# Mixture-of-experts layer behind graph attention: a narrower wait of each tile's add, and a feed-forward loop of 24 tiles a turn

## The diff under test

`tab_first` is made of other numbers. After batch 27 of 32, VectorE takes from `base` how many tiles of each expert hold a row of those batches (rounded up, `mid[:, 0]`), and how many tiles of the next expert hold nothing else (rounded down, `mid[:, 1]`). A tile of an expert that holds only rows of the first 27 batches waits for the first `mid[:, 0]` tiles of the expert before; the others wait for all of it, as before. Behind the last expert, the surplus tiles wait for the first `mid[:, 0]` tiles of that expert. The table now takes two products on TensorE into another bank (`psR`) and comes later in VectorE's order. The loop over the tiles has 24 tiles a turn in 5 turns in place of 8 tiles in 15 turns.

```diff
@@ -32,6 +32,8 @@
 ADJ_EPS = 1e-6
 PARTS = 3
 PAD_ROWS = 16 * P
+MID = 27
+RINGS = 3
 
 
 PRODUCTS = (3, 2, 1)
@@ -225,11 +227,20 @@
         cnt_i = sb("cnt_i", [E, E], I32)
         cnt_t = sb("cnt_t", [E, E], I32)
         ntile = sb("ntile", [E, E])
-        masks = sb("masks", [E, 2, E])
+        masks = sb("masks", [E, 3, E])
         masked = sb("masked", [E, 2, E])
         cols = sb("cols", [E, 2])
         iota_t = sb("iota_t", [E, NTILES])
         past = sb("past", [E, NTILES])
+        mid_i = sb("mid_i", [E, 2, E], I32)
+        mid_t = sb("mid_t", [E, 2, E], I32)
+        mid_n = sb("mid_n", [E, 2, E])
+        mid_m = sb("mid_m", [E, 2, E])
+        mid = sb("mid", [E, 2])
+        beyond = sb("beyond", [E, 1])
+        late_at = sb("late_at", [E, 1])
+        late_n = sb("late_n", [E, 1])
+        late = sb("late", [E, NTILES])
         tep = sb("tep", [1, 4 * WORDS + 3])
         ta = sb("ta", [1, NTILES])
         tb = sb("tb", [1, NTILES])
@@ -307,6 +318,8 @@
         s_sur = sem("s_sur")
         s_past = sem("s_past")
         s_tt = sem("s_tt")
+        s_late_n = sem("s_late_n")
+        s_tw = sem("s_tw")
         s_row = sem("s_row")
         s_tab = sem("s_tab")
 
@@ -366,7 +379,20 @@
 
 
         def tiles(eng, body, chains=()):
-            pipeline(eng, body, -2, 8, NTILES // 8 - 2, 8, NTILES + 1, chains)
+            turns, step = (NTILES - 16) // (8 * RINGS), 8 * RINGS
+            assert 16 + turns * step == NTILES
+            for t in range(-2, 8):
+                body(t, t // 8, t % 8)
+            with eng.Fori(0, turns) as it:
+                for chain, per in chains:
+                    chain.enter(it, per * RINGS)
+                for k in range(RINGS):
+                    for u in range(8):
+                        body(it * step + (8 + 8 * k + u), it * RINGS + (k + 1), u)
+            for chain, per in chains:
+                chain.leave(turns)
+            for t in range(8 + turns * step, NTILES + 1):
+                body(t, t // 8, t % 8)
 
         def use(i, par, off):
 
@@ -516,7 +542,12 @@
                 for par in range(2):
                     link.count(g.iota(rows[:, par, :, :, D].bitcast(I32), pattern=[[P, NC], [0, SLOTS]],
                                       base=(par - 2) * N, channel_multiplier=1))
+                link.count(g.memset(beyond[:, :], float(NTILES)))
                 link(g.memset(masks[:, :, :], 1.0))
+                link.count(g.affine_select(out=beyond[:, :], in_=beyond[:, :], compare_op=ALU.is_ge, fill=0.0,
+                                           base=1 - E, pattern=[[0, 1]], channel_multiplier=1))
+                link.count(g.affine_select(out=masks[:, 2, :], in_=masks[:, 2, :], compare_op=ALU.is_equal, fill=0.0,
+                                           base=1, pattern=[[-1, E]], channel_multiplier=1))
                 link.count(g.affine_select(out=masks[:, 0, :], in_=masks[:, 0, :], compare_op=ALU.is_ge, fill=0.0,
                                            base=0, pattern=[[-1, E]], channel_multiplier=1))
                 link.count(g.affine_select(out=masks[:, 1, :], in_=masks[:, 1, :], compare_op=ALU.is_equal, fill=0.0,
@@ -842,8 +873,23 @@
                         link.count(v.reciprocal(rows[:, q2, :, 0, D + 1:D + 2], den2[:, :].unsqueeze(2)))
                     if isinstance(b, int) and b == -3 and m == GR - 1:
                         small_weights()
+                    if isinstance(b, int) and b == MID + 1 and m == GR - 1:
+
+                        dve.wait_ge(s_rin, MID)
+                        middle()
                     if isinstance(b, int) and b == 0 and m == 0:
                         dve.wait_ge(s_late, 1)
+
+            def middle():
+
+                for k, add in enumerate((P - 1, 0)):
+                    link.count(v.scalar_tensor_tensor(out=mid_i[:, k, :], in0=base[0:E, :], scalar=float(add),
+                                                      in1=ebase[0:E, :], op0=ALU.add, op1=ALU.subtract))
+                link.after()
+                link(v.tensor_scalar(mid_t[:, :, :], mid_i[:, :, :], 7, None, ALU.arith_shift_right))
+                link(v.tensor_copy(mid_n[:, :, :], mid_t[:, :, :]))
+                link(v.tensor_tensor(mid_m[:, :, :], masks[:, 1:3, :], mid_n[:, :, :], ALU.mult))
+                link.count(v.tensor_reduce(mid[:, :], mid_m[:, :, :], AX.X, ALU.add))
 
             batches(dve, body, [(link, 2 * 16)])
 
@@ -855,12 +901,16 @@
                                         op0=ALU.add, op1=ALU.subtract))
             link(v.tensor_scalar(cnt_t[:, :], cnt_i[:, :], 7, None, ALU.arith_shift_right))
             link(v.tensor_copy(ntile[:, :], cnt_t[:, :]))
-            link(v.tensor_tensor(masked[:, :, :], masks[:, :, :], ntile[:, :].unsqueeze(1).broadcast_to([E, 2, E]),
+            link(v.tensor_tensor(masked[:, :, :], masks[:, 0:2, :], ntile[:, :].unsqueeze(1).broadcast_to([E, 2, E]),
                                  ALU.mult))
             link(v.tensor_reduce(cols[:, :], masked[:, :, :], AX.X, ALU.add))
             v.tensor_scalar(past[:, :], iota_t[:, :], cols[:, 0:1], None, ALU.is_ge).then_inc(s_past, 1)
             link.count(v.memset(tep[:, :], 0.0))
             link.count(v.memset(packf[:, :], 0.0))
+            link(v.tensor_scalar(late_at[:, :], cols[:, 0:1], mid[:, 1:2], beyond[:, 0:1], ALU.add, ALU.add))
+            link.count(v.tensor_tensor(late_n[:, :], cols[:, 1:2], mid[:, 0:1], ALU.subtract))
+            v.tensor_scalar(late[:, :], iota_t[:, :], late_at[:, 0:1], None, ALU.is_ge).then_inc(s_late_n, 1)
+            link.after()
 
             te, tw = psX[0:1, 0:NTILES], psX[0:1, N:N + NTILES]
             dve.wait_ge(s_tt, 1)
@@ -868,11 +918,12 @@
             link(v.tensor_scalar(tb[:, :], te, float(CAP), None, ALU.mult))
             v.scalar_tensor_tensor(out=tab_row[:, :], in0=ta[:, :], scalar=float(P), in1=tb[:, :],
                                    op0=ALU.mult, op1=ALU.add).then_inc(s_row, 1)
-            link.count(v.tensor_scalar(tab_first[:, :], tw, 1.0, None, ALU.add))
             link(v.tensor_scalar(tep[:, 5:NTILES + 5], te, float(E - 1), None, ALU.min))
             for k in range(7):
                 link(v.scalar_tensor_tensor(out=packf[:, :], in0=tep[:, k:k + 4 * WORDS - 3:4], scalar=float(E ** k),
                                             in1=packf[:, :], op0=ALU.mult, op1=ALU.add))
+            dve.wait_ge(s_tw, 1)
+            link(v.tensor_scalar(tab_first[:, :], psR[0:1, 0:NTILES], 1.0, None, ALU.add))
             v.tensor_copy(tab_e[:, :], packf[:, :]).then_inc(s_tab, 1)
 
             dve.wait_ge(s_b, DMA * (E + 1))
@@ -1050,6 +1101,10 @@
             pe.wait_ge(s_gin, NB)
             t_.matmul(psX[0:1, 0:NTILES], masks[:, 0, 0:1], past[:, :], start=True, stop=True)
             t_.matmul(psX[0:1, N:N + NTILES], cols[:, 1:2], past[:, :], start=True, stop=True).then_inc(s_tt, 1)
+            pe.wait_ge(s_rin, NB)
+            pe.wait_ge(s_late_n, 1)
+            t_.matmul(psR[0:1, 0:NTILES], mid[:, 0:1], past[:, :], start=True, stop=False)
+            t_.matmul(psR[0:1, 0:NTILES], late_n[:, :], late[:, :], start=False, stop=True).then_inc(s_tw, 1)
             pe.wait_ge(s_wl, DMA * 2 * E)
             pe.wait_ge(s_tab, 1)
```

## The program it belongs to

```python
# x: (32, 256, 128), adj: (32, 256, 256); 8192 tokens; 8 heads, 8 experts, 2 experts a token
def _L0_ffn_ref(x, Wg, bg, W1, b1, W2, b2):
    gate_scores = jnp.einsum('bsd,ed->bse', x, Wg) + bg
    topk_scores, topk_idx = jax.lax.top_k(gate_scores, K)        # K = 2
    topk_probs = jax.nn.softmax(topk_scores, axis=-1)
    combine = jnp.sum(topk_probs[..., None] * jax.nn.one_hot(topk_idx, E, dtype=x.dtype), axis=-2)
    out = jnp.zeros_like(x)
    for e in range(E):                                           # E = 8
        h = jax.nn.relu(jnp.einsum('bsd,hd->bsh', x, W1[e]) + b1[e])   # 128 -> 512
        y = jnp.einsum('bsh,dh->bsd', h, W2[e]) + b2[e]                # 512 -> 128
        out = out + combine[..., e:e + 1] * y
    return out

x = x + _L0_gnn_ref(_layernorm(x, axis=-1), adj, ...)   # attention, scores + log(adj + 1e-6)
x = x + _L0_ffn_ref(_layernorm(x, axis=-1), ...)
```

## Where the time went without the edit

| | |
|---|---|
| time, median of 3 | 783.54 us |
| time of the profiled execution | 781.89 us |
| its span | 780.2 us |
| TensorE (PE) busy | 678.1 us, 87% |
| VectorE (DVE) busy | 590.9 us, 76% |
| ScalarE (ACT) busy | 554.4 us, 71% |
| GpSimd (POOL) busy | 569.9 us, 73% |
| indirect adds to the output (L592) | 136, 1.556 us each |
| last store of token rows by GpSimd (L543), start | 485.06 us |

### One profiled run, no edit

One profiled execution on the slowest core, in us unless ns is written; L12 is line 12 of the kernel. 1 busy time (PEld: TensorE's weight loads), 2 busy tenths in 40 slices (PEclk: granted clock), 3 DMA queues, 4 the chain that ended last, 5 costly groups with the idle time before them and its releaser, 6 DMA issues.

```text
span 780.2 us, 28677 instructions
## 1 busy us (share of the span) xinstructions
PE 678.1 (87%) x7057; PEld 587.0 (75%) x7058; DVE 590.9 (76%) x1916; ACT 554.4 (71%) x1507; POOL 569.9 (73%) x707
## 2 busy tenths in 40 slices
PE   3589889898998989898898983799999999999993
PEld 1467777776776777677676752799999999999993
DVE  1479999999999999999999984365666566565552
ACT  3468788787878878788887761577777677677761
POOL 5645878788787878878787645376877878778685
PEclk9999999999999999999999995799999999999997
DMA  2867756464655646455564822254545545445453
GB/s 57 205 166 180 195 142 163 121 168 124 152 143 139 164 121 165 122 152 147 136 167 116 218 83 72 45 67 59 73 62 68 64 64 68 63 66 68 61 69 31
DMA packets 105667, 88.66 MB, mean 114 GB/s; under 512 B 12440, under 2 KB 90912, under 8 KB 105632
## 3 DMA queue, kind: packets, MB, share of 16 engines
q1 hardware_dynamic: 80960, 68.95, 34.2%
q0 software_dynamic: 24096, 19.03, 18.6%
q10 hardware_dynamic: 576, 0.27, 0.1%
HBM read 51.87 MB, written 36.32 MB: 113 GB/s over the span
## 4 chain that ended last, share of the span: by engine, by line
PE 32%; DMA 17%; issue 16%; POOL 15%; DVE 12%; SPq 3%; DVEq 2%; POOLq 1%; ACT 1%; ACTq 0%
DMA out<-yw,xr 7%; POOL routed_rows L543 6%; PE psS L1074 6%; PE psT L1074 5%; DMA kp<-qk_parts 5%; PE psR L1086 5%; PE psQ L1086 5%; DMA qk_parts<-parts 3%; DVE pT L781 3%; SPq L440 2%; PE psS L930 2%; PE psO L954 2%; POOL parts L566 1%; PE psT L939 1%; DMA xr<-routed_rows 1%
## 5 line engine op out<-in xcount | busy, mean ns | idle before, releaser
L592 POOL DMA_INDIRECT out<-yw,xr x136 | 211.6, 1556 | 77.8 <-DVE yw L904 39.5
L612 ACT ACTIVATE ex<-psS,nmax 128x256 f32<-128x256 f32 x512 | 215.4, 476 | 64.3 <-DVE nmax L743 59.2
L743 DVE TENSOR_REDUCE nmax<-psS 128x2 f32<-128x512 f32 x256 | 172.8, 675 | 35.8 <-PE psS L930 34.7
L543 POOL DMA_INDIRECT routed_rows<-rows,posi x128 | 127.1, 993 | 66.8 <-DVE posi L791 35.0
L781 DVE SCALAR_TENSOR_TENSOR pT<-adj_in,psT 128x512 f32<-128x512 f32 x256 | 170.7, 667 | 0.4 <-PE psT L939 0.4
L892 DVE TENSOR_SCALAR hT<-psT,b1T 128x128 f32<-128x128 f32 x272 | 82.8, 346 | 98.2 <-PE psT L1074 96.1
L939 PE MATMUL psT<-ident,ex 128*128 128x128 f32 x1024 | 155.3, 274 | 0.0
L939 PEld LDWEIGHTS psT<-ident,ex 128*128 128x128 f32 x1024 | 121.0, 141 | 4.0 <-issue 0.2
L930 PE MATMUL psS<-kp,qp 96*128 96x256 bf16 x512 | 99.7, 277 | 22.9 <-DMA kp<-qk_parts 22.0
L954 PE MATMUL psO<-pT,vaug 128*32 128x128 f32 x2048 | 83.0, 280 | 26.8 <-DVE pT L781 26.7
L694 ACT ACTIVATE hT<-psS,b1T 128x128 f32<-128x128 f32 x272 | 83.8, 359 | 13.7 <-issue 11.4
(11 more groups left out here) (134 smaller groups left out, 1102.1 us busy)
## 6 DMA issues: line engine op xcount, KB each, us to landing
qk_parts<-parts SPq DMA_DIRECT2D x32, 384.0 KB, 2.7
xr<-routed_rows SPq DMA_DIRECT2D x136, 65.0 KB
adj_in<-in_adj_t SPq DMA_DIRECT2D x32, 256.0 KB, 3.4
qp<-qk_parts SPq DMA_DIRECT2D x32, 192.0 KB
kp<-qk_parts SPq DMA_DIRECT2D x32, 192.0 KB
xin<-in_x SPq DMA_DIRECT2D x32, 128.0 KB, 3.2
qp<-qk_parts SPq DMA_DIRECT2D x32, 128.0 KB
kp<-qk_parts SPq DMA_DIRECT2D x32, 128.0 KB
```

Of the source, the lines that this page charges most:

```text
L543: g.indirect_dma_start(xs, bass.IndirectOffsetOnAxis(ap=posi[:, q, k:k + 1], axis=0), rows[:, q, c, s, :], None).then_inc(s_sc[q], DMA)
L592: g.indirect_dma_start(out, bass.IndirectOffsetOnAxis(ap=xr[:, v, D:D + 1].bitcast(U32), axis=0), yw[:, v, :], None, compute_op=ALU.add).t ...
L612: ins = s.activation(ex[:, m % 2, j * N:(j + 1) * N], psS[:, m % 2, j * N:(j + 1) * N], ACT.Exp, bias=nmax[:, m % 4, j:j + 1])
L743: v.tensor_reduce(nmax[:, (m + 2) % 4, :], psS[:, m % 2, :].rearrange("p (j k) -> p j k", j=2), AX.X, ALU.max, negate=True).then_inc(s_max, 1)
```

## Expected

It took TensorE's feed-forward pace and what follows its last tile to set the end: 783.5 - 8 (GpSimd's stalls at expert changes) - 5 (turn ends) + 1 (added VectorE operations) = 771.5 us, range 767.5 to 777.

## On the chip

Faster: a run takes 1.5% less time than it did.

| | before | after |
|---|---|---|
| time, median of 6 runs each | 783.33 us (780.43 to 784.18) | 770.89 us (770.33 to 771.79) |
| span of the profiled execution | 780.2 us | 769.4 us |
| start of GpSimd's first and last add | 499.66 and 773.87 us | 500.12 and 763.10 us |
| excess over 1.86 us at the eight changes of expert | 19.2 us in all | 0.3 us in all |
| start of the last W2 product | 767.69 us | 759.18 us |

The ratio is 0.9849 with a 95% interval of 0.9831 to 0.9866: the changed kernel is faster, by 12.4 us from median to median and by 11.8 us by the ratio (10.5 to 13.2 us by its interval). From GpSimd's first to its last add the two traces differ by 11.2 us (274.2 and 263.0 us).

A forecast was written before the change was run, and what follows sets the result against it.

The forecast's parts named there:

- idle times at the changes of expert: GpSimd's adds in the feed-forward: 2.6 us idle at each of eight changes of expert; removing them saves 8 us.
- ten turn ends: TensorE's tile loop: ten of 15 turn ends go, at 0.5 us each, saving 5 us.
- new operations: VectorE in attention: a few small added operations cost about 1 us; those behind it are hidden.
- 4 on TensorE and 4 behind it: Feed-forward: TensorE loses 4 us from tile 16 to 128 waiting for buffers; GpSimd's last add lags its product by 4 us.
- TensorE's pace set the end before: Feed-forward: TensorE runs nearly all of every 20 us, so its pace and what follows its last tile set the end.
- The case in which threefold code comes late from memory: Tile loop: a 1.96 us wait once per 8 tiles, 15 times, 29 us, giving about 804 us; chance of slower 0.04.
- two more adds between are enough: GpSimd at changes of expert: at least two more adds between give 5.6 us start to start against 4.4, ending stalls.

## Looking back

### Why the prediction was right, and where its terms were not

The forecast was 771.5 us, from 783.5 - 8 (idle times at the changes of expert) - 5 (ten turn ends) + 1 (new operations). Measured were 770.89 us. The direction and the main mechanism were right. That the sum came so near is in part luck: from first to last add the traces give 7.7 us in place of the 8 and 3.5 in place of the 5, hardly anything in place of the 1 on the other side, and these errors partly cancel; and the median of the kernel before differed by 2.6 us between two series. One statement under the sum was wrong, and its terms were mis-sized.

**Main cause: an add no longer waits for the one right before it.** Before, at each of the eight changes of expert, GpSimd started an add only when the neighbour's last one had landed: 4.2 to 4.4 us from start to start instead of 1.86, 19.2 us in all. With the wait narrowed, 0.3 us are left (0.4 with the loop of 8 tiles), and this part alone, with the loop of 8 tiles, took the kernel from 780.71 to 773.89 us. From first to last add it took 266.5 us where the kernel before took 274.2: 7.7 us of the 8 forecast. The other part of the 19.2 us is no gain, for GpSimd now goes at TensorE's pace, 236.8 us for 120 tiles or 1.97 us a tile, and no longer at its own 1.86 us.

**The forecast split these 8 us into 4 on TensorE and 4 behind it. The second was mis-sized.** From tile 8 to tile 128 TensorE gained 4.5 us with the wait alone (241.4 to 236.8 us). From the last product to the last add, the time fell from 773.87 - 767.69 = 6.2 us to 763.10 - 759.18 = 3.9 us in the changed kernel: 2.3 us and not 4 (2.7 us with the wait alone, where 3.5 us are left). GpSimd is still behind at the end, for it stands idle at tile 113 for 2 us more than usual, then makes up only 0.08 us a tile, and the last four tiles leave TensorE 1.5 to 1.9 us apart, quicker than 1.86 us an add.

**That TensorE's pace set the end before was wrong, and with it that the turn ends are a saving of their own.** With the long loop alone the kernel took 779.76 us against 780.71 us, a ratio of 0.9987 (0.9971 to 1.0003): 1.0 us gained, and at most 2.3 us by the interval, where the forecast's reasoning gives 5 us. TensorE was busy in 19.9 of 20 us, and yet the adds set the end as much as it did: in the kernel before, 135 adds at 1.86 us and the excess of the eight changes, of tile 113 and of tiles 7 to 9 make 251.1 + 19.2 + 1.4 + 1.4 = 273.1 us of the 274.2 us from first to last add. Two engines were level, and shortening the one left the other. The table of the four combinations, from first to last add of the traces, shows it:

| first to last add, us | 8 tiles a turn | 24 tiles a turn |
|---|---|---|
| wait for the whole neighbour | 274.2 | 273.6 |
| wait for the part that can share tokens | 266.5 | 263.0 |

The long loop is worth 0.6 us in the first row and 3.5 us in the second. Each cell is one trace; a fifth, of the changed kernel with the cut after 29 batches in place of 27, gives 262.8 us. The measured times point the same way, less sharply: the two ratios alone multiply to 0.9912 x 0.9987 = 0.9899, and both parts together measured 0.9849 (0.9831 to 0.9866), 3.9 us more than the product gives, which the intervals leave open by some 3 us. The kernel with the cut after 29 batches ran in the same series as the two parts and measured 0.9866 (0.9837 to 0.9895), 2.6 us more than the product.

**The turn ends, 5 us, were too much even behind the narrower wait.** Three turns of 8 took 47.4 us and a turn of 24 takes 46.5: 0.9 us for two turn ends, 0.45 us each, 4.5 us for ten. The first long turn gives 0.7 us back (47.2 us), so TensorE gained 3.9 us from tile 8 to tile 128 (236.8 to 232.9 us), and 3.5 us reached the last add.

On a loop's turn the Trainium skill says, in "Runtime: NRT & Kernel Launch", section "Instruction fetch mechanics", that a taken branch to a page of code outside the present window forces a fetch before execution goes on. The turn ends here are no such case as far as the traces show: the two instruction queues move nothing from 527 to 745 us in the kernel before, nor from 560 to 740 us in the kernel with the narrower wait and the loop of 8 tiles, whose turns of 15.8 us in that stretch hold the 0.45 us each. So the loop's code is not fetched again at each turn; what the 0.45 us are is not shown. The case in which threefold code comes late from memory once for each 8 tiles, which would have given 804 us, did not come for the same reason: in the changed kernel these queues move eight packets, 0.09 MB, between 527 and 560 us, where the loop of 8 tiles moves none, and then none until 744 us. The first long turn falls into this time and is the slow one (47.2 us against 46.5); that the packets cause it is not shown.

**The added operations, 1 us, cost less, as far as it can be read.** VectorE's block in attention starts at 427.20 us and ends at 428.20 us, but it falls into slack: the step of `base` that brackets it comes 13.96 us after the one before, against 13.84 us in the kernel before, 0.12 us more, while the step before that one, which holds none of them, differs by 0.33 us (14.13 and 13.80 us). At attention's end the table of experts is ready at 486.45 us, and the first load of a tile is issued at 490.89 us. Attention itself ends at 479.9 to 482.7 us over the five traces, whichever table they compute, so a difference of 1 us could not be read there.

**That two more adds between are enough was right.** The first adds behind a change of expert now leave the neighbour's last two or three tiles out of their wait; at least 5.6 us, three adds of 1.86 us, lie between such an add and the one that it waits for, against a landing and notice of 4.2 to 4.4 us, and no idle time is left. With the cut after 29 batches in place of 27 only one tile is left out at five of the changes, 3.72 us lie between, and 0.2 to 0.5 us beyond the 1.86 us showed at four of them and 1.4 us at the fifth, while the time stayed at 770.87 us. An add lands 3.3 us after its start, 1.55 us of which GpSimd is busy with it.

The Trainium skill, in "DMA: Bandwidth & Descriptors", section "Anatomy of one DMA — SWDGE (gpsimd) path", gives about 2.0 us of fixed cost for a DMA issued by GpSimd, most of it the receipt of the last write. This case's trace agrees roughly: 3.3 - 1.55 = 1.75 us lie between the end of GpSimd's part and the landing; how much of it is the receipt no trace here shows.

### What to carry to other kernels

When a wait guards against a conflict, ask which earlier items can really conflict; it is enough that the wait reaches back past as many steps as a landing takes, here three adds of 1.86 us against 4.3 us. An engine at 99% busy (19.93 of 20 us here) need not be the only one that sets the end: add up the other engines' own floor, steps times cadence plus their enforced waits, and if it is level with the first, the savings do not add: the one that lifts the floor has to come first. Then a cheap saving on the busy engine (fewer turns of a loop) is worth most of what it looked like, here 3.5 us of 4.5 where it was worth 0.6 before.

### What the runs showed of the hardware that was not expected

GpSimd stood idle for 2.29 us ahead of the add of tile 113 in all three kernels with the narrower wait (at 722.06, 724.75 and 723.66 us), to the hundredth the same, though no expert changes at that tile; in the kernel before it was 1.66 us and with the long loop alone 0.97 us. The rows of the three name SyncE's signal as what ended it, but the adds that tile 113 has to wait for had landed long before. It is the same add in each, the 242nd indirect DMA of GpSimd (128 stores of rows and 113 adds come before it), not the same time. A smaller one, 1.00 us ahead of the add of tile 60, is also the same to the hundredth in these three kernels, and one of 1.04 us ahead of tile 7 is so in all five. They are the 189th and the 136th indirect DMA, so 53 lie from each to the next; but in the two kernels that wait for the whole neighbour tile 60 has the usual 0.30 us, and tile 7 is also where the hardware loop begins. What it is remains open. It costs the end at most its 2.0 us: from there to the last add of the changed kernel GpSimd goes without a gap, 22 adds in 41.0 us.

The loop of 24 tiles fetched little more code: over the whole span the two instruction queues moved 0.31 and 0.20 MB in the three kernels with it, 0.26 and 0.16 MB in the two with 8 tiles a turn.
